# Layer 2's row scaling inside its turns, the eigenvalue solver's carries by pairs and doubling, and layer 3's logits with edges on the partitions

**Profiler page.** One profiled execution on the slowest core, in us unless ns is written; L12 is line 12 of the kernel. 1 busy time (PEld: TensorE's weight loads), 2 busy tenths in 40 slices (PEclk: granted clock), 3 DMA queues, 4 the chain that ended last, 5 costly groups with the idle time before them and its releaser, 6 DMA issues.

```text
span 1173.7 us, 17864 instructions
## 1 busy us (share of the span) xinstructions
PE 1019.6 (87%) x4559; PEld 764.1 (65%) x4559; DVE 870.5 (74%) x3933; ACT 614.1 (52%) x1931; POOL 246.8 (21%) x796
## 2 busy tenths in 40 slices
PE   4888777777777877699799999989999999999996
PEld 3666666666666543378678887778644446668885
DVE  6999988888888989998696566776454345555776
ACT  2333333333333987968774431126696555556555
POOL 6444444444444101000000000000000000000496
PEclk9999999999999998989899999999999999999998
DMA  6000000000000000000100000000000000000013
GB/s 173 1 1 1 2 1 2 1 1 2 1 1 1 1 1 1 0 2 1 72 2 1 1 1 1 1 1 1 1 1 0 1 0 1 1 1 1 2 53 90
DMA packets 11671, 12.50 MB, mean 11 GB/s; under 512 B 689, under 2 KB 9137, under 8 KB 11313
## 3 DMA queue, kind: packets, MB, share of 16 engines
q1 hardware_dynamic: 11568, 11.37, 3.2%
HBM read 7.17 MB, written 4.19 MB: 10 GB/s over the span
## 4 chain that ended last, share of the span: by engine, by line
PE 57%; DVE 25%; ACT 11%; issue 6%; POOL 1%; DVEq 1%; ACTq 0%; POOLq 0%
PE bank L1988 13%; PE bank L1996 9%; PE bank L1612 6%; DVE RT L557 4%; DVE sm L557 3%; PE bank L1860 2%; PE bank L1847 2%; ACT OT L1555 2%; DVE sm L747 2%; PE bank L1898 2%; PE bank L1886 2%; ACT H L1410 2%; PE bank L1615 2%; DVE scr L552 2%; PE bank L1754 1%
## 5 line engine op out<-in xcount | busy, mean ns | idle before, releaser
L1612 PE MATMUL bank<-RT 128*128 128x128 f32 (+62 forms) x504 | 173.0, 441 | 77.2 <-DVE RT L557 74.5
L1612 PEld LDWEIGHTS bank<-RT 128*128 128x128 f32 x504 | 126.7, 311 | 126.0 <-DVE RT L557 123.8
L1988 PE MATMUL bank<-H,wih_sb 128*128 128x256 f32 (+2 forms) x624 | 203.0, 474 | 2.1 <-ACT OT L1555 2.1
L1555 ACT ACTIVATE OT<-bank,bsum 128x256 f32<-128x256 f32 (+2 forms) x312 | 150.8, 566 | 92.5 <-PE bank L1996 77.1
L1988 PEld LDWEIGHTS bank<-H,wih_sb 128*128 128x128 f32 x624 | 117.3, 190 | 79.2 <-issue 49.0
L1341 ACT ACTIVATE colw<-buf,mt 128x1 f32<-128x1 f32 x126 | 37.3, 296 | 176.9 <-POOL mt L432 176.9
L1996 PE MATMUL bank<-OT,whh_sb 128*128 128x256 f32 (+2 forms) x384 | 113.8, 439 | 3.7 <-DVE OT L1246 3.7
L495 POOL TENSOR_TENSOR lnt<-stx 128x16 f32<-128x16 f32 x3 | 1.0, 335 | 545.5 <-DVE stx L1257 545.5
L1996 PEld LDWEIGHTS bank<-OT,whh_sb 128*128 128x128 f32 x384 | 72.0, 190 | 39.2 <-issue 13.6
L1612 PE MATMUL bank<-RT,buf 128*128 128x127 f32 (+62 forms) x252 | 84.7, 434 | 0.5 <-DVE buf L557 0.4
L1234 DVE TENSOR_TENSOR OT<-OT 128x256 f32<-128x256 f32 (+2 forms) x48 | 23.8, 496 | 73.3 <-ACT OT L1555 73.3
(11 more groups left out here) (504 smaller groups left out, 2427.0 us busy)
## 6 DMA issues: line engine op xcount, KB each, us to landing
out<-X SPq DMA_DIRECT2D x16, 256.0 KB, 2.3
wih_sb<-wih SPq DMA_DIRECT2D x1, 1024.0 KB, 4.9
whh_sb<-whh SPq DMA_DIRECT2D x1, 1024.0 KB, 7.0
mat<-mats SPq DMA_DIRECT2D x1, 704.0 KB, 4.5
adj_sb<-adj SPq DMA_DIRECT2D x1, 64.0 KB, 1.9
adjT_sb<-adj_t SPq DMA_DIRECT2D x1, 64.0 KB, 2.3
X<-x SPq DMA_DIRECT2D x4, 0.5 KB, 10.9
col<-cols SPq DMA_DIRECT2D x1, 23.0 KB, 2.0
```

The source lines that it names most:

```text
L1555: ins = a.activation(cut(to, w), cut(gate_bank(w, h, j), w), GATE_FN[j], bias=bsum[:, 4 * (w - 1) + j:4 * (w - 1) + j + 1])
L1612: return t.matmul(dst, column.to_broadcast([N, N]), sel, start=True, stop=True)
L1988: ins = t.matmul(cut(gate_bank(w, h, j), w), wih_sb[:, w - 1, j * D:(j + 1) * D], x_in, start=(w < SKIPS or i == 0 or j in (0, 2)), stop=( ...
```

**Timings so far.**

| what | value |
| --- | --- |
| median of three runs | 1172.8 us (1172.37 to 1174.91) |
| the profiled execution, and its span | 1175.46 us, 1173.7 us |
| PE, DVE, ACT, POOL busy | 1019.6, 870.5, 614.1, 246.8 us |
| chain that ended last | PE 57%, DVE 25%, ACT 11% |
| PE, DVE, ACT busy of the 25 us from 650 us (layer 3's logits) | 22.14, 14.03, 10.41 us |
| PE, DVE, ACT busy of the 25 us from 575 us (layer 2) | 24.95, 21.83, 21.23 us |
| L1183 DVE on `wide`, 128x1024 | 1226 ns |
| L884 DVE product of 128x896; L900 DVE sum of 128x896 | 1092 ns; 1086 ns |
| layer 2's PE chain for each group: L1798, L1808, L1818 | 0.89, 0.89, 0.86 us |

**Reference program.**

```python
def _L1_gnn_ref(features, A, W1, b1, W2, b2):
    ...
    _, U = jnp.linalg.eigh(L_norm)
    agg = jnp.einsum('mn,bnd->bmd', U.T, features)
    h = jax.nn.relu(agg @ W1 + b1)
    out = h @ W2 + b2
    return jnp.einsum('nm,bmd->bnd', U, out)

def _L2_gnn_ref(H, W_lin, W_val, a, W_out, A0, src, dst):
    ...
    Xq = (H @ W_lin.T).reshape(bt, n, h, dh)
    Xv = (H @ W_val.T).reshape(bt, n, h, dh)
    e = jnp.einsum('behd,hd->beh', jax.nn.leaky_relu(Xq[:, src] + Xq[:, dst], 0.2), a)
    e = e + jnp.log(A0[src, dst] + EPS)[None, :, None]
    ...  # softmax over the edges of one source
    Y = segment_sum(attn * Xv[:, dst], src)
    return Y @ W_out.T
...
x = _layernorm(x + _L0_gnn_ref(x, adj, ...))
x = _layernorm(x + _L1_gnn_ref(x, adj, ...))
x = _layernorm(x + _L2_gnn_ref(x, ..., adj, src, dst))
x = _layernorm(x + _L3_gnn_ref(x, adj, ...))
```

**Modification.** It has three parts. (1) In the four passes the eight carry steps keep a pair (value, value below) that is multiplied by a scaled 2x2 matrix, and all divisions are done once behind the loop; in the two rounds the fifteen serial steps become four doubling steps on 2x2 matrices. (2) Only the first 4 products with `l1w1` are made before the eigenvectors, 4 more behind them, and the other 8 inside layer 2's turns; the row scaling of six groups comes before the turns and that of the other ten in them; a quarter of the statistics (`REST`) moves behind the eigenvectors, GpSimd takes over one square root and one graph in four of ten groups' normalisation. (3) Layer 3's leaky relu times `a` is split: the linear part by nodes (`w_att`, four columns for each graph), the relu part with the edges on the partitions, weighted by `a` and summed over each head's 32 features on VectorE; ScalarE copies q in VectorE's place. The padded product is gone, and each half of the graphs gets three products that put both parts together.

```diff
+LEAD = 6
+AHEAD = 8
+HOLD = 12
+NODE_SETS = [(0, HALF - 1), (HALF, G - 4), (G - 3, G - 1)]
...
-            return (6, 7, 1, 2, 3, 4, 5)[g % 7]
+            return 4 + g % 4
+
+        def node_bank(g):
+
+            return 3 if NODE_SETS[1][0] <= g <= NODE_SETS[1][1] else 1
...
+            inv_n, wide_n = bnp[:, 8:9], bnp[:, 10:11]
+            pool.wait_ge(s_sq, 2)
+            l0_link(gp.tensor_tensor(inv_n, sc(NRM2), half[:, 0:1], ALU.pow))
+            l0_link(gp.tensor_scalar(wide_n, inv_n, inv_n, sc(NRM2), ALU.mult, ALU.mult))
+            l0_link(gp.tensor_scalar(wide_n, wide_n, -1.0, 3.0, ALU.mult, ALU.add))
+            gp.tensor_tensor(sc(TWOS), inv_n, wide_n, ALU.mult).then_inc(s_sqr, 1)
+            pool.wait_ge(f1["ready"], 2)
+            for g in range(G - LEAD):
+                b = (g + 1) * TPG - 1
+                gp.tensor_scalar(X[:, b * D:(b + 1) * D], X[:, b * D:(b + 1) * D], mean[:, b:b + 1], rstd[:, b:b + 1],
+                                 ALU.subtract, ALU.mult).then_inc(f1["normed_pool"], 1)
...
+                if k == 43:
+                    need(did(v.tensor_tensor(zup[:, :], m("wlin"), att_row[:, :], ALU.mult)))
+                    did(v.tensor_reduce(hot[:, 0:HEADS], zup[:, :].rearrange("p (h d) -> p h d", d=DH), AX.X, ALU.add))
+                if k == 44:
+                    need(n[0])
+                    v.tensor_scalar(w_att[:, :], hot[:, 0:HEADS], SLOPE / (1.0 - SLOPE), None, ALU.mult
+                                    ).then_inc(g2["weights"], 1)
...
-                two = [q.rearrange("p (r l) -> p r l", r=2) for q in small4[0:2]]
-                inv, rat = small4[2][:, 0:2 * PROBES], small4[3][:, 0:2 * PROBES]
                 last_ratio = small4[3][:, 2 * PROBES:4 * PROBES]
+                link(absolute(biggest, ends2[:, 0, :, :, :].rearrange("p c l m -> p (c l m)")))
+                link(v.scalar_tensor_tensor(out=shrink, in0=biggest[:, 0:LANE], scalar=TINY, in1=biggest[:, LANE:],
+                                            op0=ALU.max, op1=ALU.max))
+                link(v.reciprocal(shrink, shrink))
+                link(v.tensor_tensor(step2.rearrange("p m r c l -> p (r c) l m"),
+                                     ends2.rearrange("p r c l m -> p (r c) l m"),
+                                     shrink.rearrange("p (l m) -> p l m", m=HALVES).unsqueeze(1)
+                                     .to_broadcast([N, 4, LANES2, HALVES]), ALU.mult))
                 for m_ in range(HALVES):
-                    if m_:
-                        link(v.tensor_tensor(two[0], ends2[:, :, 0, :, m_],
-                                             by_lane[:, :, m_].unsqueeze(1).to_broadcast([N, 2, 2 * PROBES]), ALU.mult))
-                        link(v.tensor_tensor(two[1], two[0], ends2[:, :, 1, :, m_], ALU.add))
-                        at8, at7 = two[1][:, 0, :], two[1][:, 1, :]
-                    else:
-                        at8, at7 = ends2[:, 0, 1, :, 0], ends2[:, 1, 1, :, 0]
-                    link(v.reciprocal(inv, at8))
-                    link(v.tensor_tensor(rat, inv, at7, ALU.mult))
-                    link(v.tensor_scalar(by_lane[:, :, m_ + 1] if m_ < HALVES - 1 else last_ratio, rat, RMAX, -RMAX,
-                                         ALU.min, ALU.max))
+                    link(v.tensor_tensor(both4, step2[:, m_, :, :, :],
+                                         state[:, m_, :, :].unsqueeze(1).to_broadcast([N, 2, 2, LANES2]), ALU.mult))
+                    link(v.tensor_tensor(state[:, m_ + 1, ::-1, :], both4[:, :, 0, :], both4[:, :, 1, :], ALU.add))
+                link(v.tensor_scalar(lower, state[:, :, 1, :], 1e-37, None, ALU.add))
+                link(v.reciprocal(lower, lower))
+                link(v.tensor_tensor(lower, lower, state[:, :, 0, :], ALU.mult))
+                did(v.tensor_scalar(by_lane.rearrange("p l m -> p m l"), lower[:, 0:HALVES, :], RMAX, -RMAX, ALU.min, ALU.max))
+                link(v.tensor_scalar(last_ratio, lower[:, HALVES, :], RMAX, -RMAX, ALU.min, ALU.max))
...
+            chained = [0]
             for rnd in range(ROUNDS):
 
                 def chain(ins):
 
                     count = did(ins)
                     if rnd == ROUNDS - 1:
-                        row_stats()
+                        chained[0] += 1
+                        if chained[0] > HOLD:
+                            row_stats(min(1, FIRST.stop - seen[0]))
...
-                last2 = run[:, RUN - 2:RUN, :, :].rearrange("p r c (d m) -> p m d r c", d=2)
-                for m_ in range(RUNS - 1):
-                    for d_ in range(2):
-                        ins = did(v.tensor_tensor(turn8[:, d_, :, :], last2[:, m_, d_, :, :],
-                                                  ends[:, m_, d_, :].unsqueeze(1).to_broadcast([N, 2, 2]), ALU.mult))
-                    if rnd == ROUNDS - 1:
-                        row_stats()
+                prefix = frac[:, 1552:1552 + 8 * RUNS].rearrange("p (m d r c) -> p m d r c", d=2, r=2, c=2)
+                pair = frac[:, 1552:1552 + 8 * RUNS].rearrange("p (l r c) -> p l r c", r=2, c=2)
+                half2 = [frac[:, 1680 + 8 * RUNS * k:1680 + 8 * RUNS * (k + 1)].rearrange("p (l r c) -> p l r c", r=2, c=2)
+                         for k in range(2)]
+                for d_ in range(2):
+                    ins = did(v.tensor_copy(prefix[:, :, d_, :, :], run[:, RUN - 2:RUN, :, d_ * RUNS:(d_ + 1) * RUNS]
+                                            .rearrange("p r c m -> p m r c")))
+                need(ins)
+                for far in (1, 2, 4, 8):
+                    lanes_ = 2 * (RUNS - far)
+                    for k_ in range(2):
+                        ins = did(v.tensor_tensor(
+                            half2[k_][:, 0:lanes_, :, :],
+                            pair[:, 2 * far:, :, k_].unsqueeze(3).to_broadcast([N, lanes_, 2, 2]),
+                            pair[:, 0:lanes_, k_, :].unsqueeze(2).to_broadcast([N, lanes_, 2, 2]), ALU.mult))
                     need(ins)
-                    chain(v.tensor_tensor(ends[:, m_ + 1, :, :], turn8[:, :, :, 0], turn8[:, :, :, 1], ALU.add))
-                if rnd == ROUNDS - 1:
-                    row_stats(FIRST.stop - seen[0])
-                    need(n[0])
-                    finish_norm(FIRST)
+                    chain(v.tensor_tensor(frac[:, 1552 + 8 * far:1552 + 8 * RUNS], frac[:, 1680:1680 + 4 * lanes_],
+                                          frac[:, 1680 + 8 * RUNS:1680 + 8 * RUNS + 4 * lanes_], ALU.add))
+                chain(v.tensor_copy(ends[:, 1:RUNS, :, :], prefix[:, 0:RUNS - 1, :, :, 1]))
...
-            row_stats(B)
+            row_stats(FIRST.stop - seen[0])
...
-            finish_norm(REST)
+            finish_norm(FIRST)
...
+            input_root(FIRST)
             from_pe()
             v.tensor_copy(ZT[:, :], bank[0][:, 0:N]).then_inc(s_ask, 1)
-            dve.wait_ge(f1["ready"], 2)
-            v.scalar_tensor_tensor(out=shift[:, :], in0=mean[:, :], scalar=-1.0, in1=rstd[:, :],
-                                   op0=ALU.mult, op1=ALU.mult).then_inc(f1["ready"], 1)
+
+            def input_shift(Q, k):
+
+                dve.wait_ge(f1["ready"], k)
+                v.scalar_tensor_tensor(out=shift[:, Q], in0=mean[:, Q], scalar=-1.0, in1=rstd[:, Q],
+                                       op0=ALU.mult, op1=ALU.mult).then_inc(f1["ready"], 1)
+
             from_pe()
             v.tensor_copy(U[:, :], bank[0][:, 0:N]).then_inc(f1["u"], 1)
+            input_shift(FIRST, 1)
             from_pe()
-            v.tensor_copy(UT[:, :], bank[3][:, 0:N]).then_inc(f1["u"], 1)
+            v.tensor_copy(UT[:, :], bank[0][:, N:2 * N]).then_inc(f1["u"], 1)
+            row_stats(B)
...
+                if t == L1 + 5:
+                    need(n[0])
+                    finish_norm(REST)
+                if t == L1 + 6:
+                    input_root(REST)
+                    input_shift(REST, 3)
...
-                if t - L2A - 2 in range(G):
-                    g = t - L2A - 2
-                    dve.wait_ge(g2["proj"], g + 1)
-                    if g >= 2:
-                        dve.wait_ge(g2["gath"], g - 1)
-                    v.tensor_copy(qs[g % 2], bank[5][:, :]).then_inc(g2["q_copied"], 1)
                 if t - L2A - 3 in range(G):
                     g = t - L2A - 3
-                    dve.wait_ge(g2["gath_copied"], g + 1)
-                    v.scalar_tensor_tensor(out=wide[g % 2][:, :], in0=wide[g % 2][:, :], scalar=SLOPE,
-                                           in1=wide[g % 2][:, :], op0=ALU.mult, op1=ALU.max).then_inc(g2["lrelu"], 1)
+                    w = wide[g % 2][:, :]
+                    dve.wait_ge(g2["relu"], g + 1)
+                    link(v.tensor_tensor(w.rearrange("p (x d) -> p x d", d=D), w.rearrange("p (x d) -> p x d", d=D),
+                                         att_row[:, :].unsqueeze(1).to_broadcast([N, 2 * TPG, D]), ALU.mult))
```

(119 more changed lines are left out.)

45 lines of the change are left out of this document (18 added, 27 removed).

**Effect.** The kernel now needs 0.75% less time.

| | before | after |
| --- | --- | --- |
| median | 1173.86 us (1172.37 to 1176.15, 4 runs) | 1166.26 us (1165.73 to 1166.94, 4 runs) |
| ratio, 95% interval | | 0.9925 [0.9902, 0.9948] |
| span of the profiled execution | 1173.7 us | 1165.2 us |

A forecast was written before the change was run, and what follows sets the result against it. TensorE sets layer 3's turn of 5.68 us, with VectorE's loop then making it some 4.9; VectorE has no gap before layer 2. 1172.8 - 10.5 (layer 3) - 5 (layer 2) = 1157, stated as 1158 us, range 1147 to 1168.

The forecast's parts named there:

- 12 us or so earlier: Before layer 2: the eigenvectors come about 12 us earlier through shorter passes and rounds and the removed wait for the root.
- 3 us in the passes: Eigenvector passes on VectorE: they barely gain, 0.7 us each, 3 us in all.
- 3 in each round: Eigenvector rounds: fifteen serial steps become four doubling steps, saving 3 us in the first and as much in the second.
- the wait of 3.03: Second eigenvector round: VectorE's 3.03 us wait for the root goes, as do the statistics of 16 rows.
- First relu at 556: Start of layer 2: the first relu moves from 567.93 to about 556 us, following the earlier eigenvectors.
- net 5 us in layer 2: Up to layer 2's end: eigenvectors 12 us or so earlier, 7 us given back in the turns, net gain 5 us.
- The 7 us given back in the turns: Layer 2: eight turns carry a product with l1w1, 0.89 us each on TensorE, which binds there; 7 us lost.
- 16 turns times 0.8 us in layer 3: Layer 3: each of 16 turns becomes 0.8 us shorter, 13 us in all before deductions.
- TensorE's own work was put at 4.65: Layer 3's turn: node products of 0.7 us replace the padded product of 1.73, leaving TensorE about 4.65 us.
- The loop over VectorE: Layer 3: a loop of about 5.1 us plus one TensorE turn must fit two turns, making the turn some 4.9 us.
- the 2 to 3 us: Layer 3: softmax and the three joining products of each half take 2 to 3 us off the 13 us gain.
- The other side: VectorE stretches layer 3's turns beyond 6.1 us, costing 7; ScalarE binds in layer 2, eating the 5: 1180 us; slower 0.05.

**Why the prediction was right, and where its terms were not.**

The forecast was 1158 us (1147 to 1168), faster with 0.92. It came out at 1166.3, faster, within the range and near its upper end; the gain was 8.5 us by the profiled executions (7.6 by the medians) where 15 was the likeliest. The direction and the mechanism were right; two terms were too large, by 5.5 us in layer 3 and by 1.3 us or more in layer 2.

**The main cause of the gain** is layer 3's logits. Alone in the kernel before they made it some 6 us faster (ratio 0.9949 [0.9929, 0.9969]); TensorE's turn fell from 5.68 to 4.84 us. The other two parts, the carries and the moved statistics and scaling, have the rest. With them layer 2 ends 3.7 us earlier than in the kernel before; against the kernel with the logits alone, whose clock rose earlier in layer 2, it is 1.6 us. The ratios give some 3 us (0.9925 against 0.9949), but their intervals overlap, and a kernel with these two parts and the old logits was not run: the size of their gain is not shown. The faster carries alone changed nothing (0.9993 [0.9975, 1.0011]). The moved statistics and scaling alone made it slower (1.0057 [1.0039, 1.0076]), by 4.2 us at the end of layer 2 and 3.0 us by a fall of TensorE's clock later on.

**Why the two need each other.** In the kernel before, VectorE, inside its second eigenvector round, waits for a root that ScalarE takes only after finishing layer 1, so it goes on at 545.1 us however early it came. With the carries alone it came 5.2 us earlier, waited 8.2 us instead of 3.0 and had the eigenvectors at 565.44 us as before. Taking the root behind the round removes this wait. But it also puts work behind the eigenvectors, which without faster carries costs more than it brings. The Trainium skill (PSUM — Partial Sum Buffer, Engine vs sequencer instructions) says that the queues of ScalarE and VectorE are strictly first in, first out. That agrees with the carries-alone trace, where ScalarE's root stood behind its last copy of layer 1 and a table load of 1.28 us.

The forecast counted this wait among the gains of VectorE's chain, but did not say that the carries are worth nothing unless it goes. Its "12 us or so earlier" for the eigenvectors was 12.8, in part by luck: its terms (3 us in the passes, 3 in each round, the wait of 3.03, and 16 statistics, which take 0.20 us each) add up to 15, and the second round did end 16.8 us earlier. But 18 statistics, 3.56 us, then stood between the round and the eigenvectors, which the forecast left out.

**First relu at 556, net 5 us in layer 2: too good by 4 us, and in the sum by 1.3.** The forecast carried the eigenvectors' 12 us over to the first relu whole, and so put at nothing the work that the change moves in between. The relu came at 560.05, 7.40 us behind the eigenvectors where it had been 2.48: the scaling of six groups, begun at 551.3, and four products in 5.5 us, in most of which TensorE's clock was at 1.2 GHz (until about 557 us), stood before it. The 7 us given back in the turns were 4.2 (53.99 us from the first relu to the last sum, before 49.82): only five turns are 0.89 us longer (3.54 against 2.65), since the first three are not in step yet. The two errors partly cancel, and 3.7 us remain, of which up to 2.1 are the later rise of the clock in the kernel before. How the difference splits between the products, ScalarE's scaling and the clock stays open; a kernel with seven products ahead instead of four ended layer 2 at 614.18 us against 614.04, at a lower clock.

**16 turns times 0.8 us in layer 3, the step that failed.** The size of one steady turn was right (4.9 forecast, 4.84 measured), the reason only half. TensorE's own work was put at 4.65 and is 4.84: the eight node products take 0.79 us, 0.10 us each, hardly less than the 0.11 us of a product of 128 columns, and the gather takes 1.82 instead of 1.73. The Trainium skill (TensorE: Matmul & The Clock Gate, LDWEIGHTS (loading the stationary operand)) says that a weight load takes its time by the 128 columns of the weights. That agrees with products of four columns that cost nearly as much as 128, with weight loads busy for all of the 0.79 us. The loop over VectorE (relu, product, sum, normalisation) does not bind: with the normalisation taken out of it, the turns stayed at 4.83 and 4.84 us and only the extra 0.09 us of every second turn, and 0.28 of one, went.

What failed is the factor of 16: 0.8 us in every turn would be 13 us, and layer 3 gave 5.0 up to its first output sum. Between the starts of ScalarE's copies of v, one for each group, the first three intervals became 2.7 us longer (15.63 against 12.97). In the first ones the node products (0.8 us) run already where the padded product did not yet, and TensorE stands idle for 0.75 us once, waiting for VectorE's normalisation; the rest lies in when ScalarE gets to its copies, for between the transposes of the third and the sixth group it is only 0.7 us more (16.26 against 15.57). The seven in the middle gained 4.55 us, 0.65 each, with the three products that join both parts of the logits in one of them; the five from the first softmax on gained 1.8; what lies before and behind gained 1.2. Together 5.0 us. One microsecond of the shortfall is TensorE's clock, which fell to 1.2 GHz behind the first softmax: in the two kernels with the same layer 3 where it stayed at 2.4, the five last intervals gained 2.9 and the whole 6.0.

**The softmax cost more than the 2 to 3 us that the forecast gave to it and the joining products.** VectorE's own work in such a turn is 5.7 to 6.2 us (product and sum 2.45, normalisation 1.1, scans and what goes with them 2.2 to 2.6), more than TensorE's 4.84. TensorE's wait of 2.4 us behind the first softmax has two gates: the normalised rows, late by VectorE's order, and the copy of the transposes, late by ScalarE's. Changing either order alone left it at 2.44 us. With both changed it was gone, and layer 3's first output sum came 3.8 us sooner after layer 2 (2.8 against the kernels whose clock did not fall), while a later wait, for the softmax's division on VectorE, grew to 3.3 us. The kernel before had such a turn too, of 8.78 us with 2.86 idle, so it is not the new logits alone that make it long.

**The other side**, a slower kernel because VectorE stretches layer 3's turns beyond 6.1 us and ScalarE binds in layer 2, did not come: only one turn at the start (6.35 us) and those around the softmax are that long, and in layer 2's turns TensorE binds at 3.54 us.

**What to carry to other kernels.**

Before shortening a chain, look for the last wait in it that another engine ends: time saved ahead of such a wait turns into waiting, and moving the wait and shortening the chain may pay only as a pair, so test them as a pair. A saving for each turn counts in the turns where that engine binds; price the first turns, and those with extra work on another engine, by themselves. When a wait stays after its named cause is moved, count the groups and look at what else had just finished: two gates can open 0.3 us apart, and each hides the other. And when parts of a change are said to pay only together, run them together without the rest; that kernel is missing here.

**What the runs showed of the hardware that was not expected.**

TensorE's granted clock moved the profiled times by 1 to 3 us without any work changing; single executions of the kernel before ran from 1172.4 us at a mean granted clock of 0.984 to 1178.8 at 0.978. An idle stretch of 2.86 us behind the first softmax left it at 2.4 GHz in the kernel before and brought it to 1.2 GHz in the one with the moved statistics alone, where the turn took 3.0 us longer. In the kernel after, TensorE had a stretch of 2.43 us without work there and then this (stretch, its length, PE busy and count, granted clock, share and GB/s of the DMA):

```profile
670.00:672.00 2.00, 0.00 (x0) 1.00 0.00 0
672.00:674.00 2.00, 1.27 (x7) 0.85 0.00 0
674.00:676.00 2.00, 2.00 (x11) 0.50 0.00 0
676.00:678.00 2.00, 2.00 (x15) 0.80 0.00 0
```

In two kernels with the same layer 3, the logits alone and seven products ahead, 2.44 us without work at this place left the clock at 1.00, and the turn behind it took 4.64 us instead of 6.27.

The same fall came again at 776 us, at the start of layer 4 (0.50 over 3 us), and is where 1.4 us of the lead were lost: from the last sum of layer 3's output to the LSTM it took 61.75 us in the kernel after, 60.34 in the kernel before and 60.32 in the kernel with the normalisation one turn earlier, whose clock stayed at 2.4 GHz there. The longest idle stretch ahead of it was 1.36 us there, and the kernel before had the same and no fall. Differences of 2 us between single traces of such a kernel are within what the clock does.
